# Own PSUM banks for the steps of the last sample's third stream, and 28 groups of matmuls without a use left out

## The diff under test

For sample 15 (the last), and for it alone, seven steps of the third stream get banks of their own: LB, two quarters of SS for k and v, a third quarter for the turned k, VB for the turned q, and the two halves of FB for the context and for y. The waits follow: k no longer waits for VectorE to read q, v no longer for ScalarE's exponential of k; the turned q waits for its exponential alone, and the context for the turned k and for v. Of the K groups in BEGIN 14 of 25 stay, of those in END 8 of 25; the rest of the lists is unchanged.

```diff
 BEGIN = {
     "PE": '''
-        F:low1 K:b_low2 A:v F:low2 F:low3 F:low4 F:sum F:self A:m0 A:m1 F:gq0 A:m2 A:m3 A:m4
-        A:x0 A:m5 F:gk A:m6 A:m7 F:gq1 A:x1 K:b_n2 A:e0 F:gkt A:e1 A:e2 A:e3 F:s0 A:p0 A:e4 M:mod M:modT A:e5 A:p1
-        K:b_low3 A:e6 A:e7 F:s1 K:b_low4 K:b_n2b K:b_self K:b_lq K:b_gq0 A:p2 A:p3 A:ot F:t0 K:b_lk K:b_gv K:b_s0 A:yt
-        A:wo K:b_lv K:b_lkt F:t1 A:n1 K:b_s1 F:pv K:b_lqt A:n1b K:b_t0 F:n0 K:b_lc K:b_t1 K:b_ly A:h0 A:h1 F:n0b
-        K:b_pv K:b_n3b A:h2 F:q F:k A:h3 K:b_n0 A:w2a0 A:w2a1 K:b_lo K:b_n0b A:w2b0 K:b_q A:w2b1
+        F:low1 K:b_low2 A:v F:low2 F:low3 F:low4 F:sum F:self A:m0 A:m1 F:gq0 A:m2 A:m3 A:m4 A:x0 A:m5 F:gk A:m6 A:m7
+        F:gq1 A:x1 A:e0 F:gkt A:e1 A:e2 A:e3 F:s0 A:p0 A:e4 M:mod M:modT A:e5 A:p1 A:e6 A:e7 F:s1 K:b_low4 K:b_n2b
+        K:b_self K:b_lq K:b_gq0 A:p2 A:p3 A:ot F:t0 K:b_lk K:b_gv K:b_s0 A:yt A:wo K:b_lv K:b_lkt F:t1 A:n1 F:pv A:n1b
+        F:n0 K:b_t1 K:b_ly A:h0 A:h1 F:n0b K:b_pv A:h2 F:q F:k A:h3 A:w2a0 A:w2a1 A:w2b0 A:w2b1
     '''.split(),
 END = {
     "PE": '''
-        K:b_low2 K:b_n2 L:n2 K:b_low3 K:b_low4 A:v K:b_n2b K:b_self A:m0 A:m1 K:b_lq A:m2 A:m3
-        A:m4 A:x0 A:m5 L:n2b A:m6 K:b_gq0 A:m7 K:b_lk L:lq A:x1 A:e0 A:e1 A:e2 L:lk K:b_gv K:b_s0 A:e3 A:p0 A:e4
-        A:e5 A:p1 K:b_lv A:e6 A:e7 K:b_lkt A:p2 A:p3 A:ot L:lv A:yt A:wo K:b_s1 L:lkt K:b_lqt A:n1 L:lqt K:b_t0 L:lc
-        K:b_lc A:n1b L:ly A:h0 K:b_t1 K:b_ly K:b_pv K:b_n3b A:h1 A:h2 A:h3 A:w2a0 L:n3b A:w2a1 A:w2b0 K:b_n0 A:w2b1
-        K:b_lo K:b_n0b L:lo K:b_q
+        L:n2 A:v K:b_self A:m0 A:m1 K:b_lq A:m2 A:m3 A:m4 A:x0 A:m5 L:n2b A:m6 K:b_gq0 A:m7 K:b_lk L:lq A:x1 A:e0 A:e1
+        A:e2 L:lk A:e3 A:p0 A:e4 A:e5 A:p1 A:e6 A:e7 A:p2 A:p3 A:ot L:lv A:yt A:wo L:lkt A:n1 L:lqt K:b_t0 L:lc K:b_lc
+        A:n1b L:ly A:h0 K:b_n3b A:h1 A:h2 A:h3 A:w2a0 L:n3b A:w2a1 A:w2b0 A:w2b1 K:b_lo L:lo
     '''.split(),
...
+        L_BANKS = {"q": LB[:, :], "k": AB[0], "v": AB[1], "kT": AB[3], "qT": VB[:, :], "ctx": FB[:, 0, :], "y": FB[:, 1, :]}
+
+        def alone(it, s):
+
+            return it == PAIRS - 1 and s == 1
+
+        def lb(it, s, name):
+            return L_BANKS[name] if alone(it, s) else LB[:, :]
...
             def lin_k(it, s):
-                pe.wait_ge(*dve_lin.at(s, it, "q"))
-                dense_f(LB, w("k3", C), nl.xm).then_inc(*pe_lin.inc("k"))
+                if not alone(it, s):
+                    pe.wait_ge(*dve_lin.at(s, it, "q"))
+                dense_f(lb(it, s, "k"), w("k3", C), nl.xm).then_inc(*pe_lin.inc("k"))
 
             def lin_v(it, s):
+                if not alone(it, s):
+                    pe.wait_ge(*act_lin.at(s, it, "ek"))
+                dense_t(lb(it, s, "v"), w("v3", C), nl.xm).then_inc(*pe_lin.inc("v"))
+
+            def lin_turn_k(it, s):
                 pe.wait_ge(*act_lin.at(s, it, "ek"))
-                dense_t(LB, w("v3", C), nl.xm).then_inc(*pe_lin.inc("v"))
-
-            def lin_turn_k(it, s):
+                if not alone(it, s):
+                    pe.wait_ge(*dve_lin.at(s, it, "v"))
+                to_tokens(lb(it, s, "kT"), ke).then_inc(*pe_lin.inc("kT"))
+
+            def lin_turn_q(it, s):
+                pe.wait_ge(*act_lin.at(s, it, "eq" if alone(it, s) else "kT"))
+                to_channels(lb(it, s, "qT"), q3).then_inc(*pe_lin.inc("qT"))
+
+            def lin_ctx(it, s):
+                pe.wait_ge(*act_lin.at(s, it, "kT" if alone(it, s) else "qT"))
                 pe.wait_ge(*dve_lin.at(s, it, "v"))
-                to_tokens(LB, ke).then_inc(*pe_lin.inc("kT"))
-
-            def lin_turn_q(it, s):
-                pe.wait_ge(*act_lin.at(s, it, "kT"))
-                to_channels(LB, q3).then_inc(*pe_lin.inc("qT"))
-
-            def lin_ctx(it, s):
-                pe.wait_ge(*act_lin.at(s, it, "qT"))
+                bank = lb(it, s, "ctx")
...
             def lin_y(it, s):
+                pe.wait_ge(*act_lin.at(s, it, "qT"))
                 pe.wait_ge(*dve_lin.at(s, it, "ctx"))
+                bank = lb(it, s, "y")
```

More of the change, by code:

```diff
@@ L902, in lin_q @@
                 pe.wait_ge(*act_ln[2].at(s, it, "xm"))
-                dense_t(LB, w("q3", C), nl.xm).then_inc(*pe_lin.inc("q"))
+                dense_t(lb(it, s, "q"), w("q3", C), nl.xm).then_inc(*pe_lin.inc("q"))
             def lin_k(it, s):
-                pe.wait_ge(*dve_lin.at(s, it, "q"))
-                dense_f(LB, w("k3", C), nl.xm).then_inc(*pe_lin.inc("k"))
+                if not alone(it, s):
+                    pe.wait_ge(*dve_lin.at(s, it, "q"))
+                dense_f(lb(it, s, "k"), w("k3", C), nl.xm).then_inc(*pe_lin.inc("k"))
             def lin_v(it, s):
+                if not alone(it, s):
+                    pe.wait_ge(*act_lin.at(s, it, "ek"))
+                dense_t(lb(it, s, "v"), w("v3", C), nl.xm).then_inc(*pe_lin.inc("v"))
+            def lin_turn_k(it, s):
                 pe.wait_ge(*act_lin.at(s, it, "ek"))
-                dense_t(LB, w("v3", C), nl.xm).then_inc(*pe_lin.inc("v"))
-            def lin_turn_k(it, s):
-                pe.wait_ge(*dve_lin.at(s, it, "v"))
-                to_tokens(LB, ke).then_inc(*pe_lin.inc("kT"))
-            def lin_turn_q(it, s):
-                pe.wait_ge(*act_lin.at(s, it, "kT"))
-                to_channels(LB, q3).then_inc(*pe_lin.inc("qT"))
-            def lin_ctx(it, s):
-                pe.wait_ge(*act_lin.at(s, it, "qT"))
+                if not alone(it, s):
[6 more added lines that the diff above has]
+                pe.wait_ge(*act_lin.at(s, it, "kT" if alone(it, s) else "qT"))
+                pe.wait_ge(*dve_lin.at(s, it, "v"))
+                bank = lb(it, s, "ctx")
                 for c in range(C):
                     for t in range(TT):
-                        last = mm(LB[:, c * P:(c + 1) * P], kT[:, t, c * P:(c + 1) * P],
+                        last = mm(bank[:, c * P:(c + 1) * P], kT[:, t, c * P:(c + 1) * P],
                                   vt[:, t, c * P:(c + 1) * P], t == 0, t == TT - 1)
@@ L929, in lin_y @@
             def lin_y(it, s):
+                pe.wait_ge(*act_lin.at(s, it, "qT"))
                 pe.wait_ge(*dve_lin.at(s, it, "ctx"))
+                bank = lb(it, s, "y")
                 for t in range(TT):
                     for c in range(C):
-                        last = mm(LB[:, t * D + c * P:t * D + (c + 1) * P], q3s[:, c, t * P:(t + 1) * P], lctx[:, c, :])
+                        last = mm(bank[:, t * D + c * P:t * D + (c + 1) * P], q3s[:, c, t * P:(t + 1) * P], lctx[:, c, :])
                 last.then_inc(*pe_lin.inc("y"))
@@ L1092, in lin_exp_k @@
                 for c in range(C):
-                    last = act.activation(ke[:, c, :], LB[:, c * T:(c + 1) * T], ACT.Exp, bias=eb[:, c:c + 1],
+                    last = act.activation(ke[:, c, :], lb(it, s, "k")[:, c * T:(c + 1) * T], ACT.Exp, bias=eb[:, c:c + 1],
                                           accum_out=ks[:, c:c + 1])
@@ L1098, in lin_turned_k @@
                 act.wait_ge(*pe_lin.at(s, it, "kT"))
-                act.activation(kT[:, :, :].rearrange("p t c -> p (t c)"), LB[:, :], ACT.Copy).then_inc(*act_lin.inc("kT"))
+                act.activation(kT[:, :, :].rearrange("p t c -> p (t c)"), lb(it, s, "kT"), ACT.Copy).then_inc(*act_lin.inc("kT"))
             def lin_turned_q(it, s):
                 act.wait_ge(*pe_lin.at(s, it, "qT"))
-                act.activation(q3s[:, :, :].rearrange("p c t -> p (c t)"), LB[:, :], ACT.Copy).then_inc(*act_lin.inc("qT"))
+                act.activation(q3s[:, :, :].rearrange("p c t -> p (c t)"), lb(it, s, "qT"), ACT.Copy).then_inc(*act_lin.inc("qT"))
             def lin_tanh(it, s):
@@ L1405, in lin_q @@
                 dve.wait_ge(*pe_lin.at(s, it, "q"))
-                dve.tensor_tensor(q3[:, :, :], LB[:, :].rearrange("p (t n) -> p t n", t=TT),
+                dve.tensor_tensor(q3[:, :, :], lb(it, s, "q").rearrange("p (t n) -> p t n", t=TT),
                                   row("bq3").unsqueeze(1).to_broadcast([P, TT, D]), ALU.add).then_inc(*dve_lin.inc("q"))
@@ L1416, in lin_k @@
                 dve.wait_ge(*pe_lin.at(s, it, "k"))
-                dve.tensor_reduce(kmx[:, :], LB[:, :].rearrange("p (c t) -> p c t", c=C), AX, ALU.max)\
+                dve.tensor_reduce(kmx[:, :], lb(it, s, "k").rearrange("p (c t) -> p c t", c=C), AX, ALU.max)\
                     .then_inc(*dve_lin.inc("mk"))
@@ L1425, in lin_v @@
                 dve.wait_ge(*pe_lin.at(s, it, "v"))
-                dve.tensor_tensor(vt[:, :, :], LB[:, :].rearrange("p (t n) -> p t n", t=TT),
+                dve.tensor_tensor(vt[:, :, :], lb(it, s, "v").rearrange("p (t n) -> p t n", t=TT),
                                   row("bv3").unsqueeze(1).to_broadcast([P, TT, D]), ALU.add).then_inc(*dve_lin.inc("v"))
@@ L1440, in lin_ctx @@
                 for c in range(C):
-                    last = dve.scalar_tensor_tensor(out=lctx[:, c, :], in0=LB[:, c * P:(c + 1) * P],
```

(3 more changed lines are left out.)

## The program it belongs to

```python
xn = layer_norm(x, norm_g, norm_b)
q = (xn @ Wq + bq).reshape(B, T, H, dh)
k = (xn @ Wk + bk).reshape(B, T, H, dh)
v = (xn @ Wv + bv).reshape(B, T, H, dh)
q = softmax(q, axis=-1)
k = softmax(k, axis=1)
ctx = einsum('bnhd,bnhl->bhdl', k, v)
y = einsum('bnhd,bhdl->bnhl', q, ctx).reshape(B, T, D)
scale, shift = split(silu(emb) @ emb_W + emb_b, 2)
h = layer_norm(y, sn_g, sn_b) * (1.0 + scale) + shift
return x + gate_msa * (silu(h) @ out_W + out_b)
```

## Baseline

| | |
|---|---|
| median of 3 runs | 1213.13 us (1210.59 to 1214.96) |
| the profiled execution's own time | 1211.48 us |
| its span in the profile | 1209.8 us |
| TensorE busy | 1099.1 us (91%) |
| VectorE busy | 874.4 us (72%) |
| ScalarE busy | 550.8 us (46%) |
| mean granted TensorE clock | 0.99 of full speed |
| chain of work that ended last | VectorE 43%, TensorE 42%, issue 5%, ScalarE 4%, DMA 3% |

### One profiled run, no edit

The page is one execution under the profiler, slowest core; times in us unless marked ns, Lnnn a source line. Parts: engine busy times, 40 slices in busy tenths (PEclk is TensorE's granted clock), DMA queues, the critical chain, the costliest instruction groups (busy, mean ns, idle before and its releaser), DMA issues.

```text
span 1209.8 us, 19652 instructions
## 1 busy us (share of the span) xinstructions
PE 1099.1 (91%) x7750; PEld 850.0 (70%) x7750; DVE 874.4 (72%) x1744; ACT 550.8 (46%) x930; POOL 111.7 (9%) x213
## 2 busy tenths in 40 slices
PE   5787999999999999999999999999999999999798
PEld 2565767777777867777786767777786777777476
DVE  2558496886959687795959688695968779595533
ACT  2133436264454625355454626445463536446343
POOL 1010101010100101010010101010010101001000
PEclk9899999999999999999999999999999999999899
DMA  9612120405022030403113050402204040301200
GB/s 378 251 45 59 39 50 1 111 2 111 2 60 53 10 103 1 112 1 82 31 41 72 1 111 2 111 2 62 51 12 101 1 111 2 92 12 43 46 9 9
DMA packets 49071, 72.46 MB, mean 60 GB/s; under 512 B 8258, under 2 KB 37586, under 8 KB 48082
## 3 DMA queue, kind: packets, MB, share of 16 engines
q1 hardware_dynamic: 48980, 71.21, 22.0%
HBM read 54.12 MB, written 16.79 MB: 59 GB/s over the span
## 4 chain that ended last, share of the span: by engine, by line
DVE 43%; PE 42%; issue 5%; ACT 4%; DMA 3%; POOL 2%; SPq 1%; DVEq 0%; ACTq 0%; POOLq 0%
PE SS L617 12%; PE VB L617 11%; DVE mx_ L1371 10%; PE FB L617 10%; PE LB L617 4%; DVE S L1291 2%; DVE S L1288 2%; DVE mx_f L1293 2%; DVE sm_f L1300 2%; DVE S L1295 2%; DMA W<-in_low 2%; POOL PR L603 2%; ACT L1110 1%; PE FB L785 1%; DVE bias L1227 1%
## 5 line engine op out<-in xcount | busy, mean ns | idle before, releaser
L617 PE MATMUL SS<-stack 98*128 98x256 bf16 (+1 forms) x1024 | 147.2, 277 | 19.4 <-DMA stack<-scr 7.4
L1371 DVE TENSOR_REDUCE mx_<-SS 128x4 f32<-128x1024 f32 x128 | 150.3, 1217 | 4.1 <-PE SS L617 4.1
L1066 ACT ACTIVATE probs<-SS 128x1024 f32<-128x1024 f32 x128 | 125.8, 1025 | 56.0 <-PE SS L617 56.0
L617 PEld LDWEIGHTS SS<-stack 98*128 98x128 bf16 (+1 forms) x1024 | 93.8, 99 | 67.1 <-DVE mx_ L1371 15.9
L617 PE MATMUL SS<-xm_a,W 128*128 128x256 f32 x512 | 117.3, 382 | 0.1
L617 PE MATMUL VB<-big_a,W 128*128 128x256 f32 x512 | 115.6, 379 | 0.0
L617 PEld LDWEIGHTS SS<-xm_a,W 128*128 128x128 f32 x512 | 94.8, 190 | 17.3 <-issue 5.4
L617 PEld LDWEIGHTS VB<-big_a,W 128*128 128x128 f32 x512 | 96.2, 190 | 12.4
L603 POOL TENSOR_TENSOR PR<-PR,ri_f 128x640 f32<-128x640 f32 x32 | 40.6, 1270 | 552.9 <-DVE ri_f L1302 552.9
L1343 DVE TENSOR_SCALAR big_f<-FB,V 128x256 f32<-128x256 f32 x64 | 27.9, 478 | 67.5 <-PE FB L617 67.5
L1003 ACT ACTIVATE kt<-FB 128x128 f32<-128x128 f32 x16 | 4.4, 277 | 147.9 <-PE FB L617 147.9
(11 more groups left out here) (223 smaller groups left out, 2153.0 us busy)
## 6 DMA issues: line engine op xcount, KB each, us to landing
stack<-scr SPq DMA_DIRECT2D x256, 64.0 KB, 3.2
scr<-part SPq DMA_DIRECT2D x96, 128.0 KB, 1.9
stack<-scr SPq DMA_DIRECT2D x64, 128.0 KB, 3.3
graph<-in_adj SPq DMA_DIRECT2D x16, 440.0 KB, 4.1
W<-in_low SPq DMA_DIRECT2D x2, 2048.0 KB, 19.5
x<-in_x SPq DMA_DIRECT2D x16, 256.0 KB, 4.2
W<-in_w SPq DMA_DIRECT2D x1, 4096.0 KB, 16.9
out_x<-lout SPq DMA_DIRECT2D x16, 256.0 KB, 3.5
```

Source lines behind the costliest of these rows:

```text
L617: return pe.matmul(out_, lhsT, rhs, start=start, stop=stop)
L1066: act.activation(probs[:, u % 4, :, :].rearrange("p a t -> p (a t)"), SS[:, u % 2, :], ACT.Exp)\
L1371: dve.tensor_reduce(mx2[:, :, 2 * u:2 * u + 2].rearrange("p t k -> p k t"), SS[:, u % 2, :].rearrange("p (k t n) -> p k t n", k=2, t=TT), ...
```

## On the chip

Run time stayed within half a per cent, down by 0.44%.

The change makes the kernel faster by a little under half a per cent: the ratio of after to before is 0.9956, 95% interval 0.9941 to 0.9971.

The account below looks back on a forecast made before the run. The prediction took the lone stream's chain of waits at the two ends as the bound, with the steady state unchanged. 1213.1 less 5.0 (drain) and 0.3 (fill) gave about 1208; forecast 1208.0 us, between 1205.2 and 1211.0.

Parts of the forecast that it names:

- a chain of 5.5 us between the reading of q and the context: In the drain, VectorE's chain replaces the 10.55 us from q's matmuls to the context's; about 5.0 us saved.
- The chain's links: In the drain: VectorE's passes about 0.70 us each, exponentials about 1.0, turn of k 0.66, its copy 0.65.
- the 24 matmuls without a use: In the drain, between k and v: gone with the banks, so v follows k at once; within the 5.0 us.
- the drain's other groups: In the drain, the remaining removed matmuls without a use: inside waits for VectorE, worth nothing.
- the removed groups of the fill: In the fill: 0.3 us may be saved at the end by 20 matmuls; the others lie in waits.
- the 20 matmuls ahead of the next sample's first step: In the fill at 80.57 us: hold that step by about 1 us, of which 0.3 us may reach the end.
- the fill's term: In the fill: 0.3 us taken off the total time by removing matmuls without a use.
- The strongest way to slower: In fill and drain, idler TensorE gets the lower clock: +3.7 and +4 us, giving 1215.5 us; slower: chance 0.05.

## Review

### Why the prediction came true in the drain and failed in the fill

- The main cause of the measured gain (1212.08 to 1206.81 us, ratio 0.9956, 0.9941 to 0.9971) is the last sample's third stream, running alone: its time between the output steps of samples 14 and 15 fell from 30.43 to 25.48 us. With separate banks k and v follow q on TensorE without waiting, and VectorE's work on q and k bounds the stretch. With the drain's part of the change alone the kernel took 1207.80 us, against 1211.50 before on the same chip.
- The prediction took 5.0 us out of the drain, from a chain of 5.5 us between the reading of q and the context in the place of 10.55. That was right in mechanism and size: the chain measured 5.77 us, the drain lost 4.95. The chain's links came out as they were taken from like steps, 0.6 to 0.7 us for each pass of VectorE over 512 columns and 1.03 for the exponentials, all but the last: the prediction ended on ScalarE's copy of the turned k, 0.65 us, while in the trace TensorE's turn of q and 4 matmuls without a use, 0.44 us each, are what the context follows.
- It counted the 24 matmuls without a use together with the banks, and that pairing was needed. With the banks alone and all such groups kept, the stretch took 28.32 us: TensorE, no longer waiting, still had to run the 24 matmuls (2.78 us) between k and v. With these 24 left out as well it took 26.32.
- It said that the drain's other groups sat inside waits and were worth nothing. That step failed: they were inside waits, or nearly, while every step used one bank (taken out with the single bank kept, they left 30.26 us of 30.43, once 3.05 us of matmuls slowed by the lower clock are taken off), but with the banks in place their removal shortened the stretch by 0.84 us more (26.32 to 25.48). The medians do not show this part: 1206.88 us with these groups kept, 1207.80 without them. The missed 0.84 us is hidden in a total that comes out right, since the chain was estimated as if those groups were not there.
- It gave the removed groups of the fill 0.3 us, for the 20 matmuls ahead of the next sample's first step, and nothing for the others, as lying in waits. That step failed, with its sign. The next sample's first step did lose the 20 matmuls ahead of it: it started 3.20 us after VectorE began to read the first sample's q of the transformer block, where it had started 3.71 us after. But the low-rank layer's next step, which needs VectorE's copies, stood 6.55 us after that point in both kernels, and nothing was left over of the gain. In its place came a loss: two traces with the short list of the fill show the modulations' 16 matmuls at the lower granted clock, 3.59 and 3.52 us in the place of 1.92, and 51.01 and 50.97 us between the first two samples' x1 (VectorE's step that adds the low-rank layer's output to x), where five traces with the old list have 50.53 to 50.66. That the one removed group ahead of these matmuls, 8 matmuls without a use, had held the clock up follows from the order and was not tried alone. The cost of 0.4 us is below what the times can show: the fill's list alone measured 1.0009 (0.9994 to 1.0024).
- That the total came so close, 1208.0 us forecast and 1206.81 measured, is in part luck: the fill's term had the wrong sign, and the difference of the medians, 5.27 us, is by the ratio's interval known only to between 3.5 and 7.2 us (an estimate: 0.9941 and 0.9971 of 1212.08 us). The drain's two stretches, 30.43 and 25.48 us, are the firmer evidence.
- The strongest way to slower was the lower clock in fill and drain, at 1215.5 us. In the drain of the changed kernel it did not come in the trace, where the granted clock is 1.00 throughout. But the mechanism was close: with the drain's list shortened and the single bank kept, v's and the output's matmuls ran at the lower clock, 3.25 and 3.78 us in the place of 1.99, and the kernel took 1213.91 us, 1.0023 of before (1.0010 to 1.0036).

What stays open: ahead of the output's matmuls TensorE has nearly the same work and waits in the changed kernel as in that slower one. It got the full clock in both traces with this drain and the banks, and half of it in the one trace of the slower kernel. Whether it falls in other executions is not known. Their mean granted clocks give a hint: on average over a kernel's executions it was 0.986 to 0.987 in the four kernels with the change's short list in the drain, the fill or both, and 0.989 to 0.990 in the three others (before, the banks alone, and the banks with only the 24 matmuls left out); in which stretches it was lower is not on record. Nor is it settled why the drain's part alone gave 3.70 us in the medians where its stretch lost 4.95; the interval of its ratio (0.9958 to 0.9987) is wide enough to hold both, and a single execution can lose a microsecond or more in the steady state, where the lists are alike: of the stretches from one sample's x1 to the next, which take about 69.0 us, one took 70.62 in the trace of the whole change and one 69.80 in that of before.

### What to carry to other kernels

Matmuls without a use that may keep TensorE's clock up cost little as long as they fill waits; when a change takes the waits away, look at what then stands between two real steps in the engine's order, and take out those groups with the waits, not before. Here the banks with only the 24 matmuls between k and v left out measured 0.9964, as good as the whole change within the noise, while the drain's groups taken out without the banks cost time (1.0023). At the ends of a pipeline, where banks stand free because the other streams have ended, one bank for each step of the last stream lets the engines overlap; by itself that took 2.11 us out of the drain.

### What was not expected of the hardware

Some 50 us into the kernel, after a wait of 1.87 us where 8 short matmuls had stood, the lower granted clock came in both traces with the short list of the fill (0.61 between 52 and 56 us in that of the whole change), while in the drain of the changed kernel the clock stayed at 1.00 across a wait of 2.38 us (ahead of the last turn of the normalised y). And the clock's cost depends on where it falls. In the fill 1.67 us of longer matmuls became 0.4 us of longer fill: VectorE worked beside them, and the delay came through by ScalarE, which copies the modulations ahead of the graph attention's exponential, so that this started 0.45 us later. In the drain with the short list and the single bank, 3.05 us of longer matmuls became 2.88 us of longer drain.
